# A fused graph network and mixture of experts on one core: second bias moved from TensorE to VectorE, first weights fetched by the sync queue, loops unrolled

## The chip, the core and the metric

The kernel runs on one core of a Trainium2 chip. A core has five engines that run their own instruction streams and wait for each other through semaphores: TensorE (PE; the loads of its stationary operand are shown as PEld), VectorE (DVE), ScalarE (ACT), GpSimd (POOL) and the sync engine (SP), which here only issues DMA transfers. Matmul results land in PSUM, in eight banks; all else lives in SBUF or in DRAM. The metric is the device time of one execution in microseconds (us). Less is better.

## What is computed

```python
x = x + gnn(layernorm(x), adj, ...)      # 8 graphs of 1024 nodes, 128 wide, 3 layers with a GRU cell
x = x + ffn(layernorm(x), ...)           # 8192 tokens, 8 experts, each token goes to its best 2

gate_scores = x @ Wg + bg
mask = one_hot(top_k(gate_scores, 2)).sum(-2)
h = gelu(einsum('td,edh->teh', xf, W1) + b1)     # 128 -> 256 for each expert
y = einsum('teh,ehd->ted', h, W2) + b2           # 256 -> 128
out = einsum('ted,te->td', y, mask)              # sum of the two experts of a token
```

All arrays are float32. The kernel computes an expert only for the tokens that chose it.

## The kernel before

**Two stages.** `graphs` works through the 8 graphs, and beside it normalises, scores and routes the tokens of finished graphs: GpSimd scatters each token's row to two places of a DRAM buffer `sorted_x`, one region of it for each expert. `experts` then works through 46 tiles of 512 sorted rows. Graphs 0 to 4 make round 0 with 27 tiles (0 to 26), graphs 5 to 7 make round 1 with 19 (27 to 45). Every float32 operand is split into a high and a low part, so that three TensorE products give a float32 result.

**A tile of the expert stage** passes through the engines in three steps of a software pipeline, `step(n)`. On TensorE, step n transposes tile n+2 into bank `XT` (L1425), multiplies tile n+1 by the first weights into `U` (L1436, six matmuls) and tile n by the second weights into two banks `Y[0]`, `Y[1]` (L1454, eight matmuls each; each bank holds 2 x 128 rows times the high and the low part of the second weights). The second bias enters `Y` through a matmul of its own ahead of each eight (L1447, an operand of two rows, `b2_all` and `ones_r`). On ScalarE, step n copies the low half of `Y` to `ylo` (L1299, tile n-1), makes `xT_hi` (L1305, tile n+2), the two gelus (L1312) and `g_hi` (L1316, tile n+1). On VectorE, step n adds `Y` and `ylo` into `yo` (L1355, tile n-1), makes `xT_lo` (L1360, tile n+2), copies bias and first weights of the tile's expert into `bias1` and `w1` (L1364, L1365, tile n+2), and makes `g_lo` (L1371, L1373, tile n+1). The number of the tile's expert is read from the table `tab_e` into a register of each engine that needs it (`values_load`, L1361, L1440). SP loads tile n+3 into `xg` (L1203) and stores `yo` of tile n-1 to `sorted_y` (L1210).

**Work hung into certain steps.** Graph 7 is routed while the first tiles run: VectorE gets `route.residual` at the end of steps -1 and 0, `route.norm` at 1, `compare`, `break_ties`, `select` at 8, 9, 10, `places` at 12, and the table of round 1 (`plan.first_tiles`, `plan.rows`) at 13 and 15. After `places` GpSimd scatters graph 7. SP waits for that scatter at step 18, then zero-fills the ends of the regions (`plan.pad`, two fills in each of steps 18 to 21).

**Gathering.** When all tiles of a round are stored, GpSimd gathers, graph by graph, the two result rows of each token into one of two buffers `got` (L1287, 16 gathers for a graph, 128 in all). The row numbers `y_rows` come from `result_rows`, seven rounds of small GpSimd operations. VectorE adds the pair and the residual (`total`, L1405 and L1407, three parts for a graph), ScalarE's queue stores the graph. The gather of graph q waits until `total` of graph q-2 is through:

```python
need(pool, summed, PARTS * (q - 1))
```

`total` of graph q is placed in the program: from step `SUM_AT` on one part after each step, `PERIOD` steps for a graph, as long as whole periods fit (`SUMS_IN_STEPS`), and for all other graphs after the last step. Before: `SUM_AT` 32, `PERIOD` 4, so graphs 0, 1 and 2 are summed within the steps and 3 to 7 behind them.

**Loops.** In `graphs` the body `pair` handles two graphs. Pairs 0 and 3 are written out, pairs 1 and 2 are a hardware loop of two passes. In `experts` the first 16 and the last steps are written out, and those between are loops over two steps.

Of the kernel before, what the change touches and what calls it, by code (L numbers as in the profile page):

```python
# [6 lines left out]
I32 = mybir.dt.int32  # L7
# [39 lines left out]
RS = SPARE + max(TILES) * CH  # L47
# [282 lines left out]
class Plan:  # L330
# [94 lines left out]
    def rows(self, dve, r):  # L425
# [20 lines left out]
        nc.vector.tensor_scalar(self.tab_x[:, at], row_of[:, 0:NT], float(SPARE), None, ALU.min)  # L446
# [4 lines left out]
    def spare(self, sp):  # L451

        sp.wait_ge(self.made, 1)
        for r in range(ROUNDS):
            sp.dma_start(self.sorted_x[r][SPARE:SPARE + CH, :].rearrange("(p t) d -> p t d", p=P),
                         self.zeros[:, :, :].to_broadcast([P, CT, P])).then_inc(self.padded, 16)
# [9 lines left out]
class Weights:  # L466
# [3 lines left out]
    def __init__(self, nc, sem, W1, W2, stage, first_a):  # L470
# [11 lines left out]
        self.high = sem("w_high")  # L482

# [4 lines left out]
    def split_first(self, dve):  # L488
        dve.wait_ge(self.w1_in, 16)
        self.nc.vector.tensor_copy(self.w1[:, :, 0:HC * P], self.w1_raw).then_inc(self.high, 1)  # L490
        dve.wait_ge(self.high, 1)
        self.nc.vector.tensor_tensor(self.w1[:, :, HC * P:2 * HC * P], self.w1_raw, f32(self.w1[:, :, 0:HC * P]), ALU.subtract)
# [585 lines left out]
def experts(nc, weights, b1, b2, out, bank, x2, ident, sorted_x, sorted_y, route, plan, sem):  # L1078
# [5 lines left out]
    tab_e, tab_x, unused = plan.tab_e, plan.tab_x, plan.unused  # L1084
    with ExitStack() as ctx:
# [10 lines left out]
        b2_raw = sb("b2_raw", [2, E, P])  # L1096
        w1_all, w2_all = weights.w1, weights.w2
        b1_all = sb("b1_all", [P, E, HC])
        b2_hi = sb("b2_hi", [2, E, P], R32)
        b2_all = sb("b2_all", [2, E, 2, P], R32)  # L1100
        b2_zero = sb("b2_zero", [2, E, P])
        is_low = sb("is_low", [2, 1])
        ones_f = sb("ones_f", [2, P])
        ones_r = sb("ones_r", [2, P], R32)
# [4 lines left out]
        row_in = sb("row_in", [P, B * T * TOP])  # L1109
        row_out = sb("row_out", [P, B * T * TOP])  # L1110
        row_less = sb("row_less", [P, B * T * TOP])
        y_rows = sb("y_rows", [P, B, T, TOP], I32)
# [6 lines left out]
        ylo = [sb(f"ylo{h}", [P, 2, P]) for h in range(2)]  # L1119
# [5 lines left out]
        made = sem("made")  # L1125
# [3 lines left out]
        row_step = sem("row_step")  # L1129
        y_rows_made = sem("y_rows_made")  # L1130
# [4 lines left out]
        w1_set = sem("w1_set")  # L1135
# [5 lines left out]
        y_low = sem("y_low")  # L1141
# [10 lines left out]
        ROUTED = 16  # L1152


        PART_TILES = (3, 3, 2)
        PARTS = len(PART_TILES)
        PERIOD = PARTS + 1
        SUM_AT = (FIRST_TILE[1] + 6) // 2 * 2
        SUMS_IN_STEPS = (M + 1 - SUM_AT) // PERIOD
        LOOP_END = (M - 4) // 2 * 2  # L1160

        def of(table, m):
            return table[0:1, m:m + 1] if isinstance(m, int) else table[0:1, bass.ds(m, 1)]

        def there(m):
            return not isinstance(m, int) or 0 <= m < M

        def evens(m, p):

            return 2 * (m // 2) if not isinstance(m, int) else m - p  # L1170

        def loop(eng, step, summing=None):

            end = LOOP_END if summing is None else SUM_AT
            for n in range(-3, ROUTED):
                step(n, n % 2)
            with eng.Fori(ROUTED // 2, end // 2) as i:
                for k in range(2):
                    step(2 * i + k, k)
            for n in range(end, M + 1):  # L1180
                step(n, n % 2)
                q, part = divmod(n - SUM_AT, PERIOD)
                if summing is not None and q < SUMS_IN_STEPS:
                    summing(q, part)
            if summing is not None:
                for q in range(SUMS_IN_STEPS, B):
                    for part in range(PERIOD):
                        summing(q, part)

        @block.sync  # L1190
        def _(sp):
            sp.dma_start(b_raw[:, :], b1.rearrange("e (c j) -> (e c) j", j=P)).then_inc(b_in, 16)
            for i in range(2):
                sp.dma_start(b2_raw[i:i + 1, :, :], b2.rearrange("(o e) d -> o e d", o=1)).then_inc(b_in, 16)

            def step(n, k, r_in, r_out):
                m = n + 3
                if there(m):
                    p = 1 - k
                    need(sp, xt_full, m - 1)  # L1200
                    sp.sem_inc(e_passed, 1)
                    row = nc.values_load(of(tab_x, m), engines=[mybir.EngineType.SP], min_val=0, max_val=SPARE)
                    sp.dma_start(xg[p][:, :, :], sorted_x[r_in][bass.ds(row, CH), :].rearrange("(p t) d -> p t d", p=P)).then_inc(x_in[p], 16)  # L1203
                m = n - 1
                if there(m):
                    p = 1 - k
                    sp.wait_ge(yo_made, 2 * m + 2)
                    at = m - FIRST_TILE[r_out]
                    dst = sorted_y[r_out][CH * at:CH * at + CH, :] if isinstance(m, int) else sorted_y[r_out][bass.ds(CH * at, CH), :]
                    sp.dma_start(dst.rearrange("(p t) d -> p t d", p=P), yo[p][:, :, :]).then_inc(y_stored[p], 16)  # L1210

            for n in range(-3, ROUTED):
                step(n, n % 2, 0, 0)
            begin = ROUTED
            for r in range(1, ROUNDS):
                first = FIRST_TILE[r]

                pad_at = (first - 8) // 2 * 2
                if begin < pad_at:
                    with sp.Fori(begin // 2, pad_at // 2) as i:  # L1220
# [272 lines left out]
```

## Time and profile before

| | |
|---|---|
| median of 3 runs | 826.02 us (825.59 to 827.17) |
| profiled execution: span from first to last instruction | 825.5 us |
| TensorE busy | 683.1 us (83%) |
| VectorE busy | 572.5 us (69%) |
| GpSimd busy | 404.7 us (49%) |
| ScalarE busy | 399.1 us (48%) |
| first and last bias matmul (L1447) | 506.1 us, 735.9 us |
| first and last gather (L1287) | 648.9 us, 816.2 us |

The profiled execution is one run with the hardware profiler on. Its span is read as a time axis: the graph stage takes it up to about 480 us, the expert tiles from about 490 to 738 us, and what is left is gathering. Busy shares are means over all of these stages.

### The profile page before, as it was taken

Reading aid. Unit: us, or ns where it says so; the run is one execution under the profiler, and the core shown is the slowest. Engines: PE = TensorE matmul, PEld = TensorE weight load, DVE = VectorE, ACT = ScalarE, POOL = GpSimd, SP = SyncE. Lnnn points to the kernel's source line nnn. Section 1 sums busy time; section 2 is a strip of 40 time slices with the busy share of each in tenths; the row PEclk is TensorE's granted clock in tenths of the full one; section 3 lists DMA queues with packets and bytes.
Section 4 is the critical chain, followed back from the end, with each engine's and each line's share of the span. In section 5 each row is a group of like instructions: output and inputs, shape, how many; then the busy total and the mean of one; then the engine's idle time right before and its main releaser. Section 6 shows DMA issues by size and latency. Waiting matters only on the chain. (4 is left out here: it accounts for less than half of the span.)

```text
span 825.5 us, 12769 instructions
## 1 busy us (share of the span) xinstructions
PE 683.1 (83%) x3459; PEld 539.5 (65%) x3460; DVE 572.5 (69%) x1299; ACT 399.1 (48%) x733; POOL 404.7 (49%) x416
## 2 busy tenths in 40 slices
PE   3899999999997999999999928999999999970000
PEld 2677887787786887777877716677777777750000
DVE  4578878879887879888788756667766677751111
ACT  2345373373472463643733416877777777740000
POOL 3023132554662663655546623500770477777764
PEclk9999999999999999999999967999999999995555
DMA  9217222241240141141231412323473456643222
GB/s 309 76 52 223 109 87 92 71 147 40 71 172 27 57 175 41 50 174 53 88 116 52 128 40 77 127 91 104 153 208 110 124 155 176 186 132 100 76 73 60
DMA packets 55125, 90.87 MB, mean 110 GB/s; under 512 B 7306, under 2 KB 28960, under 8 KB 55074
## 3 DMA queue, kind: packets, MB, share of 16 engines
q1 hardware_dynamic: 35124, 67.66, 24.6%
q0 software_dynamic: 8192, 16.79, 7.0%
q10 hardware_dynamic: 11758, 5.84, 2.6%
q8 instruction: 19, 0.31, 0.2%
q14 instruction: 32, 0.26, 0.1%
HBM read 60.91 MB, written 29.36 MB: 109 GB/s over the span
## 5 line engine op out<-in xcount | busy, mean ns | idle before, releaser
L202 POOL DMA_INDIRECT sorted_x<-xr,rows_now x128 | 135.4, 1058 | 87.2 <-DVEq L329 51.2
L1287 POOL DMA_INDIRECT got<-sorted_y,y_rows x128 | 127.7, 998 | 72.6 <-issue 39.3
L712 POOL TENSOR_TENSOR zh<-zt,hT 128x512 f32<-128x512 f32 x48 | 63.9, 1331 | 197.0 <-ACT zt L803 197.0
L987 PE MATMUL bank<-A,hN_hi 128*128 128x512 f32 x384 | 154.6, 403 | 0.0
L987 PE MATMUL bank<-A,hN_lo 128*128 128x512 f32 x384 | 151.5, 395 | 0.0
L1454 PE MATMUL bank<-A,g_hi 128*128 x368 | 100.0, 306 | 0.0
L1454 PE MATMUL bank<-A,g_lo 128*128 x368 | 90.2, 280 | 0.0
L791 ACT ACTIVATE ag_hi<-bank 128x512 fp32r<-128x512 f32 x48 | 28.6, 596 | 115.3 <-PE bank L987 115.3
L1454 PEld LDWEIGHTS bank<-A,g_hi 128*128 128x128 f32 x368 | 69.2, 188 | 22.8 <-issue 22.8
L987 PEld LDWEIGHTS bank<-A,hN_hi 128*128 128x128 f32 x384 | 72.6, 189 | 17.2 <-DVE hN_lo L877 1.9
L987 PEld LDWEIGHTS bank<-A,hN_lo 128*128 128x128 f32 x384 | 72.6, 189 | 15.4
L1436 PE MATMUL bank<-xT_hi,w 128*128 128x512 f32 x184 | 70.9, 426 | 0.0
L1454 PEld LDWEIGHTS bank<-A,g_lo 128*128 128x128 f32 x368 | 69.5, 189 | 0.0
L1312 ACT ACTIVATE g<-bank,bias 128x512 f32<-128x512 f32 x92 | 62.6, 688 | 5.8 <-PE bank L1436 1.6
L996 PE MATMUL bank<-ag_hi,wi_hi 128*128 128x512 f32 x144 | 59.6, 414 | 6.2 <-DVE ag_lo L897 6.2
L996 PE MATMUL bank<-hT_hi,wh_hi 128*128 128x512 f32 x144 | 59.7, 415 | 5.0 <-DVE hT_lo L837 2.1
L801 ACT ACTIVATE rt<-bank,brz 128x512 f32<-128x512 f32 x48 | 33.2, 691 | 59.7 <-PE bank L996 59.1
L831 DVE TENSOR_SCALAR A<-stage 128x1024 fp32r<-128x1024 int32 x64 | 61.1, 988 | 0.0
L1405 DVE TENSOR_TENSOR fo<-got 128x384 f32<-128x384 f32 (+1 forms) x24 | 12.4, 517 | 69.5 <-DMA got<-sorted_y,y_rows 69.5
L1299 ACT ACTIVATE ylo<-bank 128x256 f32<-128x256 f32 x92 | 34.8, 380 | 51.1 <-PE bank L1454 49.9
L897 DVE TENSOR_TENSOR ag_lo<-bank,ag_hi 128x512 fp32r<-128x512 f32 x48 | 32.6, 689 | 37.5 <-ACT ag_hi L791 36.0
L996 PE MATMUL bank<-ag_hi,wi_lo 128*128 128x512 f32 x144 | 57.8, 401 | 0.0
(190 smaller groups left out, 1518.9 us busy)
## 6 DMA issues: line engine op xcount, KB each, us to landing
stage<-in_adj_dram SPq DMA_DIRECT2D x64, 512.0 KB, 3.8
xg<-sorted_x SPq DMA_DIRECT2D x46, 256.0 KB, 2.7
sorted_y<-yo SPq DMA_DIRECT2D x46, 256.0 KB, 2.1
sorted_x<-zeros SPq DMA_DIRECT2D x18, 256.0 KB, 2.6
out_dram<-fo ACTq DMA_DIRECT2D x8, 512.0 KB
sorted_x<-xr,rows_now POOLq DMA_INDIRECT x128, 2.4
got<-sorted_y,y_rows POOLq DMA_INDIRECT x128
x<-in_x_dram ACTq DMA_DIRECT2D x2, 512.0 KB, 7.3
```

The costliest lines, as they stand in the source:

```text
L202: self.nc.gpsimd.indirect_dma_start(out=self.sorted_x[round_of(b)], out_offset=bass.IndirectOffsetOnAxis(ap=self.rows_now[:, t, k:k + 1].b ...
L712: nc.gpsimd.tensor_tensor(zh[c][:, :], zt[c][:, :], hidden(l, hT)[:, c, :], ALU.mult).then_inc(zh_done, 1)
L801: nc.scalar.activation(rt[c][:, :], R[:, :], ACT.Sigmoid, bias=brz[:, 0:1]).then_inc(r_done, 1)
L831: nc.vector.tensor_scalar(A[half][:, t, :], stage[:, t % STG, :], 0, None, ALU.not_equal).then_inc(a_made, 1)
L897: nc.vector.tensor_tensor(ag_lo[c][:, :], AG[c][:, :], f32(ag_hi[c][:, :]), ALU.subtract).then_inc(ag_los, 1)
L987: ins = nc.tensor.matmul(AG[c][:, :], h[:, t, :], A[g][:, t, CH * c:CH * c + CH], start=(t == 0 and h is hidden(l, hN_hi)), stop=(t == T - ...
L996: ins = nc.tensor.matmul(dst[:, :], w, r, start=(start and i == 0), stop=(stop and i == 2))
L1287: nc.gpsimd.indirect_dma_start(out=got[p][:, t, j, :], out_offset=None, in_=sorted_y[r], in_offset=bass.IndirectOffsetOnAxis(ap=y_rows[:, ...
L1299: nc.scalar.activation(ylo[h][:, :, :], Y[h][:, :].rearrange("p (t s d) -> p t s d", t=2, s=2)[:, :, 1, :], ACT.Copy).then_inc(y_low, 1)
L1312: nc.scalar.activation(g[p][c][:, :], U[2 * p + c][:, :], ACT.Gelu, bias=bias1[p][:, c:c + 1]).then_inc(g_made, 1)
L1436: ins = nc.tensor.matmul(U[2 * p + c][:, :], w, r[p][:, :], start=(i == 0), stop=(i == 2))
L1454: ins = nc.tensor.matmul(Y[h][:, 2 * P * t:2 * P * t + 2 * P], gh[k][c][:, rows], w2_all[:, bass.ds(e, 1), c, :, :].rearrange("p o s d -> ...
```

## The change

In the expert stage: the bias matmuls are gone from TensorE, and the low halves of `Y` are no longer copied by ScalarE. VectorE adds `b2_all` (now held in all 128 partitions) to the low half, `yb`, and then `yb` to the high half, `yo`. The copies of `w1` and `bias1` are gone from VectorE: SP issues them as two DMA transfers for each tile, from SBUF to SBUF (128 pieces of 2 KB, and 128 pieces of 8 bytes). `result_rows` moves from GpSimd to VectorE, as one wide operation in place of seven rounds, at the end of steps 10 (round 0) and 17 (round 1). `total` is placed from step 36 with period 6, so only graph 0 is summed within the steps. SP's pads start at step 19. All loops, that of `graphs` too, are written out. SP fetches nothing in `experts` until the first bias is in place (`b_taken`). The zero rows that unused tiles read become seven tiles of their own, filled in the graph stage.

```diff
-            pair(0)
-            with eng.Fori(1, B // 2 - 1) as it:
+            for it in range(B // 2):
                 pair(it)
-            pair(B // 2 - 1)
...
-        PERIOD = PARTS + 1
-        SUM_AT = (FIRST_TILE[1] + 6) // 2 * 2
+        PERIOD = 6
+        SUM_AT = 36
         SUMS_IN_STEPS = (M + 1 - SUM_AT) // PERIOD
-        LOOP_END = (M - 4) // 2 * 2
+        TABLES = {13: (1, True, False), 15: (1, False, True)}
+        ROWS = {10: 0, 17: 1}
+        STEPS = range(-3, M + 1)
...
+            sp.wait_ge(weights.low, 1)
+            sp.wait_ge(b_taken, 1)
+            def weights_in(m):
+                k = m % 2
+                e = nc.values_load(of(tab_e, m), engines=[mybir.EngineType.SP], min_val=0, max_val=E - 1)
+                need(sp, g_made, 2 * m - 2)
+                sp.sem_inc(e_passed, 1)
+                sp.dma_start(f32(w1[k][:, :]), f32(w1_all[:, bass.ds(e, 1), :].rearrange("p o c -> p (o c)"))).then_inc(w1_in[k], 16)
+                sp.dma_start(bias1[k][:, :], b1_all[:, bass.ds(e, 1), :].rearrange("p o c -> p (o c)")).then_inc(w1_in[k], 16)
...
-                    for h in range(2):
-                        act.wait_ge(down, 2 * m + h + 1)
-                        need(act, yo_made, 2 * m + h - 1)
-                        nc.scalar.activation(ylo[h][:, :, :], Y[h][:, :].rearrange("p (t s d) -> p t s d", t=2, s=2)[:, :, 1, :],
-                                             ACT.Copy).then_inc(y_low, 1)
...
+                    e = nc.values_load(of(tab_e, m), engines=[mybir.EngineType.DVE], min_val=0, max_val=E - 1)
                     for h in range(2):
-                        dve.wait_ge(y_low, 2 * m + h + 1)
+                        dve.wait_ge(down, 2 * m + h + 1)
+                        y = Y[h][:, :].rearrange("p (t s d) -> p t s d", t=2, s=2)
+                        nc.vector.tensor_tensor(yb[h][:, :, :], y[:, :, 1, :], b2_all[:, bass.ds(e, 1), :].to_broadcast([P, 2, P]),
+                                                ALU.add).then_inc(y_biased, 1)
+                    need(dve, y_stored[p], 16 * (m // 2))
+                    for h in range(2):
+                        dve.wait_ge(y_biased, 2 * m + h + 1)
+                        y = Y[h][:, :].rearrange("p (t s d) -> p t s d", t=2, s=2)
+                        nc.vector.tensor_tensor(yo[p][:, 2 * h:2 * h + 2, :], y[:, :, 0, :], yb[h][:, :, :], ALU.add).then_inc(yo_made, 1)
...
-                    pe.wait_ge(w1_set, m + 1)
+                    pe.wait_ge(w1_in[p], 32 * (m // 2 + 1))
...
                     for h in range(2):
                         need(pe, yo_made, 2 * m + h - 1)
                         pe.sem_inc(e_passed, 1)
-                        nc.tensor.matmul(Y[h][:, :].rearrange("p (t w) -> p t w", t=2), ones_r[:, :],
-                                         b2_all[:, bass.ds(e, 1), :, :].rearrange("p o s d -> p o (s d)").to_broadcast([2, 2, 2 * P]),
-                                         start=True, stop=False)
```

How the instructions stand on VectorE for one tile in the middle of the expert stage, before. `bank5` and `bank6` are `Y[0]` and `Y[1]`, `bank4` is `XT`; TENSOR_LOAD reads the expert's number, and an ISA row is an address or a wait that depends on a register.

```order
L1355 TENSOR_TENSOR yo1<-bank5,ylo0 128x256 [waits y_stored1,y_low]
L1355 TENSOR_TENSOR yo1<-bank6,ylo1 128x256 [waits y_low]
L1360 TENSOR_TENSOR xT_lo0<-bank4,xT_hi0 128x512 [waits x_hi]
L1361 TENSOR_LOAD tab_e
L1361 ISA x2
L1364 ISA [waits g_made]
L1364 COPY bias1_0<-b1_all 128x2
L1365 ISA
L1365 COPY w1_0<-A0 128x512
L1371 TENSOR_TENSOR g_lo10<-g10,g_hi10 128x512 [waits down,g_his0]
L1373 TENSOR_TENSOR g_lo11<-g11,g_hi11 128x512 [waits g_his1]
```

The same stretch on VectorE in the changed program:

```order
L1325 TENSOR_LOAD tab_e
L1325 ISA x2
L1329 ISA [waits down]
L1329 TENSOR_TENSOR yb0<-bank5,b2_all 128x256
L1329 TENSOR_TENSOR yb1<-bank6,b2_all 128x256 [waits down]
L1335 TENSOR_TENSOR yo0<-bank5,yb0 128x256 [waits y_biased,y_stored0]
L1335 TENSOR_TENSOR yo0<-bank6,yb1 128x256 [waits y_biased]
L1340 TENSOR_TENSOR xT_lo1<-bank4,xT_hi1 128x512 [waits x_hi]
L1346 TENSOR_TENSOR g_lo00<-g00,g_hi00 128x512 [waits down,g_his0]
L1348 TENSOR_TENSOR g_lo01<-g01,g_hi01 128x512 [waits g_his1]
```

The load of the expert's number has moved from behind `xT_lo` to the front of the adds; there are four adds of 256 elements where there were two, and the two copies are gone.

SP for one tile in the same stretch, in the changed program. Before, only its first four rows and its last stood there (L1202, L1203, L1210).

```order
L1197 TENSOR_LOAD tab_x [waits xt_full]
L1197 ISA x2
L1198 ISA
L1198 DMA xg0<-sorted_x0 128x512
L1183 TENSOR_LOAD tab_e
L1183 ISA x2
L1186 ISA [waits g_made]
L1186 DMA w1_1<-A0 128x512
L1187 ISA
L1187 DMA bias1_1<-b1_all 128x2
L1207 DMA sorted_y0<-yo0 128x512 [waits yo_made]
```

The two new transfers and the second register load stand between the load of `xg` and the store of `yo`.

VectorE at the end of the steps, in the changed program: `got1` and `fo1` are first those of graph 1. Before, the first rows of this kind behind the last tile's adds were those of graph 3.

```order
L1335 TENSOR_TENSOR yo1<-bank5,yb0 128x256 [waits y_biased,y_stored1]
L1335 TENSOR_TENSOR yo1<-bank6,yb1 128x256 [waits y_biased]
L1383 TENSOR_TENSOR fo1<-got1 128x384 [waits got_in1]
L1385 TENSOR_TENSOR fo1<-fo1,x2 128x384 [waits summed]
L1383 TENSOR_TENSOR fo1<-got1 128x384
L1385 TENSOR_TENSOR fo1<-fo1,x2 128x384 [waits summed]
L1383 TENSOR_TENSOR fo1<-got1 128x256
L1385 TENSOR_TENSOR fo1<-fo1,x2 128x256 [waits summed]
```

The sums of graphs 1 and 2 have moved from within steps 36 to 42 to behind the last step.

## Rows read from the trace of the kernel before

**Rows 1.** Page, busy tenths in 40 slices of the span: TensorE and GpSimd.

```profile
PE   3899999999997999999999928999999999970000
POOL 3023132554662663655546623500770477777764
```

**Rows 2.** Instructions of one line, L1447: count, ns min/median/max, first and last start.

```profile
L1447 PE MATMUL bank<-b_all,ones_r x92: 485/497/791, 506.1 to 735.9; 2*128 x92
```

**Rows 3.** Timeline of one tile: start us, us, engine, line, operation, idle before.

```profile
621.73 0.40 PE L1436 MATMUL bank<-xT_hi,w 128*128 128x512 f32 x1
...
622.05 0.18 PEld L1447 LDWEIGHTS bank<-b_all,ones_r 2*128 2x128 f32 x1 [0.36 <-issue]
...
622.48 0.19 PEld L1454 LDWEIGHTS bank<-A,g_hi 128*128 128x128 f32 x1 [0.25 <-issue]
...
623.29 0.19 PEld L1454 LDWEIGHTS bank<-A,g_lo 128*128 128x128 f32 x1
...
624.03 0.19 PEld L1454 LDWEIGHTS bank<-A,g_hi 128*128 128x128 f32 x1 [0.24 <-issue]
...
624.20 0.68 DVE L1373 TENSOR_TENSOR g_lo<-g,g_hi 128x512 fp32r<-128x512 f32 x1
...
624.80 0.42 DVE L1355 TENSOR_TENSOR yo<-bank,ylo 128x256 f32<-128x256 f32 x1
...
627.00 0.18 PEld L1447 LDWEIGHTS bank<-b_all,ones_r 2*128 2x128 f32 x1 [0.36 <-issue]
```

**Rows 4.** Timeline of VectorE around step 12.

```profile
569.95 0.69 DVE L1360 TENSOR_TENSOR xT_lo<-bank,xT_hi 128x512 fp32r<-128x512 f32 x1 [0.52 <-ACT xT_hi L1305]
570.80 0.17 DVE L1364 COPY bias<-b_all 128x2 f32 x1 [0.16 <-ACT g L1312]
...
573.16 0.23 DVE L300 TENSOR_SCALAR offset<-offset,keep_count 128x8 f32<-128x8 f32 x1
...
575.28 0.76 DVE L1355 TENSOR_TENSOR yo<-bank,ylo 128x256 f32<-128x256 f32 x2 [0.24 <-DVE slots L325]
```

**Rows 5.** Timeline of VectorE, first steps of the expert stage.

```profile
491.14 0.17 DVE L1338 COPY b_all<-bank 128x16 f32<-128x16 f32 x1 [0.17 <-DVE slots L325]
...
492.70 1.27 DVE L1344 SCALAR_TENSOR_TENSOR b_all<-b_hi,is_low,b_raw 2x1024 fp32r<-2x1024 f32 x1
...
513.92 1.63 DVE L232 BATCH_NORM_STATS2 r_st<-x 128x6 f32<-128x128 f32 x8
...
516.54 0.74 DVE L1355 TENSOR_TENSOR yo<-bank,ylo 128x256 f32<-128x256 f32 x2
```

**Rows 6.** Timeline of SP, first two pads.

```profile
599.42 1.93 SPq L462 DMA_DIRECT2D sorted_x<-zeros  x2
```

**Rows 7.** Page, DMA issues: engine, count, KB each, median us to landing.

```profile
xg<-sorted_x SPq DMA_DIRECT2D x46, 256.0 KB, 2.7
sorted_y<-yo SPq DMA_DIRECT2D x46, 256.0 KB, 2.1
```

**Rows 8.** Timeline of VectorE at the second pass of the graph loop.

```profile
254.46 1.65 DVE L232 BATCH_NORM_STATS2 stats<-x 128x6 f32 x8 [3.03 <-issue]
```

**Rows 9.** Timeline of TensorE, one matmul that comes once in a graph.

```profile
251.47 0.20 PE L178 MATMUL bank<-sel_bf,earlier 128*128 128x72 bf16 x1 [0.63 <-DVE sel L292]
...
312.36 0.20 PE L178 MATMUL bank<-sel_bf,earlier 128*128 128x72 bf16 x1 [0.72 <-DVE sel L292]
...
368.59 0.21 PE L178 MATMUL bank<-sel_bf,earlier 128*128 128x72 bf16 x1 [0.56 <-DVE sel_bf L291]
```

**Rows 10.** Timeline of VectorE, last add of a tile and last part of graph 3's sum.

```profile
737.97 0.42 DVE L1355 TENSOR_TENSOR yo<-bank,ylo 128x256 f32<-128x256 f32 x1 [1.14 <-ACT ylo L1299]
...
740.43 0.42 DVE L1405 TENSOR_TENSOR fo<-got 128x256 f32<-128x256 f32 x1
```

**Rows 11.** Timeline of GpSimd, the 49th of 128 gathers, the first of graph 3.

```profile
712.51 0.94 POOL L1287 DMA_INDIRECT got<-sorted_y,y_rows  x1 [0.30 <-issue]
```

More of the change, by code:

```diff
@@ L46 @@
 SPARE = E * REG
-RS = SPARE + max(TILES) * CH
+RS = SPARE + (E - 1) * CH
 def round_of(b):
@@ L1118, in experts @@
         g_lo = [[sb(f"g_lo{i}{c}", [P, CH], R32) for c in range(HC)] for i in range(2)]
-        ylo = [sb(f"ylo{h}", [P, 2, P]) for h in range(2)]
+        yb = [sb(f"yb{h}", [P, 2, P]) for h in range(2)]
         yo = [sb(f"yo{i}", [P, CT, P]) for i in range(2)]
@@ L1134, in experts @@
         x_lo = sem("x_lo")
-        w1_set = sem("w1_set")
+        w1_in = [sem(f"w1_set{i}") for i in range(2)]
+        y_biased = sem("y_biased")
         u_full = sem("u_full")
@@ L1150, in experts, with round_at, part_after @@
         block = ctx.enter_context(nc.Block())
-        ROUTED = 16
         PART_TILES = (3, 3, 2)
         PARTS = len(PART_TILES)
-        PERIOD = PARTS + 1
-        SUM_AT = (FIRST_TILE[1] + 6) // 2 * 2
+        PERIOD = 6
+        SUM_AT = 36
         SUMS_IN_STEPS = (M + 1 - SUM_AT) // PERIOD
-        LOOP_END = (M - 4) // 2 * 2
+        TABLES = {13: (1, True, False), 15: (1, False, True)}
+        ROWS = {10: 0, 17: 1}
+        STEPS = range(-3, M + 1)
         def of(table, m):
-            return table[0:1, m:m + 1] if isinstance(m, int) else table[0:1, bass.ds(m, 1)]
+            return table[0:1, m:m + 1]
         def there(m):
[L1166 to L1188, printed above, removed]
+            return 0 <= m < M
+        def round_at(m):
+            return sum(m >= f for f in FIRST_TILE[1:ROUNDS])
+        def part_after(n):
+            q, part = divmod(n - SUM_AT, PERIOD)
+            return (q, part) if 0 <= q < SUMS_IN_STEPS and part <= PARTS else None
         @block.sync
@@ L1204, in step @@
                 m = n - 1
                 if there(m):
-                    p = 1 - k
+                    r = round_at(m)
                     sp.wait_ge(yo_made, 2 * m + 2)
[L1208 to L1220, printed above, removed]
-                        for k in range(2):
-                            step(2 * i + k, k, r - 1, r - 1)
-                sp.wait_ge(plan.tab_done, r + 1)
-                sp.sem_inc(e_passed, 1)
-                sp.wait_ge(route.scattered, 16 * TOP * T * FIRST_GRAPH[r + 1])
-                sp.sem_inc(e_passed, 1)
-                end = (first + 3) // 2 * 2
-                for n in range(pad_at, end):
-                    if n < pad_at + E // 2:
-                        plan.pad(sp, r, 2 * (n - pad_at), 2 * (n - pad_at) + 2)
-                    if n == first - 3:
-                        sp.wait_ge(plan.padded, 16 * (ROUNDS + E * (r + 1)))
-                    step(n, n % 2, r if n + 3 >= first else r - 1, r if n - 1 >= first else r - 1)
-                begin = end
@@ L1407, in total @@
                 nc.vector.tensor_tensor(fo[p][:, t, :], fo[p][:, t, :], x2[:, T * q + first:T * q + first + n, :], ALU.add).then_inc(fo_made, 1)
-            loop(dve, step, total)
+            for n in STEPS:
+                step(n)
+                at = part_after(n)
+                if at and at[1] < PARTS:
+                    total(*at)
+            for q in range(SUMS_IN_STEPS, B):
+                for part in range(PARTS):
+                    total(q, part)
         @block.tensor
```

264 lines of the change are left out of this document (136 added, 128 removed).

## The prediction

> **What bounds the kernel now.** I read the page's slices first. TensorE is busy at nine tenths from the second slice to three or four before the end; behind it GpSimd works alone [rows 1]. So there are two bounds, one behind the other: TensorE to the last tile, then GpSimd's gathers. The reader should see in the slices that work taken from TensorE helps only if the gathers start earlier by as much.
>
> Next the timeline of one tile. The same bias matmul comes back after 4.95 us (622.05, 627.00), and TensorE has only short gaps marked "issue" [rows 3]. VectorE adds the finished half tile at 624.80 and is through at 625.22, while TensorE wants that bank again at 627.00. So 1.8 us of cover lies over whatever is hung in ahead of VectorE's adds. First and last bias matmul are 229.8 us apart [rows 2]: 45 steps of 4.95 and a few stalls.
>
> Last the end. The last tile's add ends at 738.4 (737.97 + 0.42) [rows 10]. The first gather of graph 3 starts at 712.51 [rows 11], 25.9 before that add, and from there to the end of the span it is 113.0. Graph 3 did not wait for its buffer, because graph 1 had been summed within the steps.
>
> **The change part by part.** All is set against the profiled execution, 825.5 us; the median of the runs, 826.0, is 0.5 more, and I add that at the end.
>
> *Pace of a tile.* TensorE alone: the first bias matmul holds it from 622.05 to 622.48 (0.43), the second from 623.41 (623.29 and one spacing of 0.12) to 624.03 (0.62) [rows 3]. 4.95 less these is 3.90, and 3.54 if the gap of 0.36 ahead of the first goes too. But a round trip through VectorE now is as long. The last first-layer matmul of a tile ends at 622.13 and VectorE starts the second `g_lo` at 624.20, 2.07 later [rows 3]. Behind it stands the load of the expert's number: today a copy behind such a load starts 0.85 after the instruction ahead of it (569.95, 570.80) although that one takes 0.69 [rows 4]. Then two `yb` and the first `yo`: a pair of such adds takes 0.76, so one follows another after 0.34, and the last takes 0.42 [rows 4]. The `yb` is not on this trace; its shape and operands are those of `yo`, so I price it the same (bounds 0.27, if only its 256 elements at the rate of the 512-wide add count, and 0.42). That is 2.07 + 0.85 + 0.68 + 0.42 = 4.0 until the bank is free. From there TensorE does sixteen second-layer matmuls, four transposes and six first-layer matmuls: today 622.48 to 627.08 (622.13 + 4.95), less the 0.62 of the bias, 3.98. The trip serves two steps, so the pace is (4.0 + 3.98) / 2 = 4.0, with 0.1 for two semaphores (estimate) 4.05. It is longer than TensorE's own 3.90, so VectorE's trip sets it. 45 steps x 0.90: **-40.5**. The copies that leave ScalarE are off this trip, the `w1` copies too.
>
> *Cover gone.* With the trip as the bound, what is hung in ahead of the adds is paid in full, where 1.8 of it was free; a piece in the very next step hides behind the delay that the first left (steps 9, 13, 37). `norm` 2.6 (513.92 to 516.54) [rows 5] and `places` 2.1 (573.16 to 575.28) [rows 4] cost 1.8 more each, and the table at step 15, as many small operations as `places`, too. `compare` has two operations of 512 elements, 0.68 each [rows 3], and a small one: 1.4. `residual` is one such: 0.6. At step 10 `select` (0.9) now has `result_rows` behind it: three operations of 560 elements, 0.74 each by the 0.68 of 512, and two small ones, 2.7; together 3.6. At step 17, with 336 elements, 1.9. Two parts of graph 0's sum: 1.9. Together **+14.8** (bounds 6, if half the cover stays, and 17).
>
> *Sync queue.* A tile needs two register loads and four issues. Two pads take 1.93 with one load between them [rows 6]; with 0.85 for the load an issue is 0.54. So at most 2 x 0.85 + 4 x 0.54 = 3.9 for a tile: it fits into 4.05. With two pads more (2.8) it is 6.7 in steps 19 to 22, 2.6 too long in each, 10 in all, of which the queue's lead of a tile and a half takes some: **+3.5** (0 to 8). What queues behind the pads is `xg`, then `w1`, and TensorE waits for both.
>
> *Start.* SP now fetches the first tile after `b_taken`, done at 491.3 [rows 5]: a load of 0.85 and 2.7 to landing [rows 7], 3.6 later than today. Today VectorE prepares the second bias until 493.97 [rows 5], some 0.6 past the first tile's `xT_hi`; that goes: **+3.0** (2 to 4).
>
> *Unrolled graph loop.* One matmul that comes once in a graph shows its length: 60.9 us from 251.47 to 312.36, 56.2 to 368.59 [rows 9]. The long one begins with the second pass of the loop, where VectorE idles 3.03 us for nothing that the profile shows [rows 8], and nowhere else so. I take the difference, **-4.7** (-3.0, the idle alone, to -7, if entry and passes cost too). The larger zero fill of the graph stage lies beside TensorE's work there, and nobody waits for it before the stage ends; if it did, its price is that of more transfers of the kind in [rows 7].
>
> *End.* Graph 3's gather now waits for graph 1's sum, which stands behind the last tile's adds. Today graph 3's sum, in the same place, has its last waited-for add done at 740.85 [rows 10], 2.5 after the last tile. So the first of the last 80 gathers starts 2.8 behind the last add (with the usual 0.30 ahead of a gather), where today it starts 25.9 ahead of it: +28.7, less 1 (estimate) because graphs 3 and 4 are then gathered with no tiles beside them: **+27.7** (26 to 29). What GpSimd saves by losing `result_rows` lies in front of a wait for the tiles and gives nothing.
>
> Sum: -40.5 + 14.8 + 3.5 + 3.0 - 4.7 + 27.7 = **+3.8**: 829.3, in terms of the median **829.8**.
>
> **A rule against the new transfers.** The last thing TensorE waits for in a tile's weights is the bias transfer, 128 pieces of 8 bytes. Transfers of 256 KB land 2.1 to 2.7 after their issue [rows 7]; by the prices above SP issues the bias of tile n+4 3.3 after tile n's adds (store, two loads, two issues: 3 x 0.54 + 2 x 0.85), and TensorE begins that tile's first-layer matmuls 6.1 after those adds (three paces, 12.15, less 4.4 of trip gone by then and 1.65 of matmuls). That leaves 2.8 for the landing: just in time, and the sum stands. The Trainium skill, page "DMA: Bandwidth & Descriptors", section Specifications, says that pieces under 512 bytes do not run at line rate, because the engine reads, modifies and writes. No row here shows 8-byte pieces, and the page gives no price; by that rule a landing of twice 2.1 is thinkable, which is the second rival below and would give 850 in place of 829.8.
>
> **Rivals.**
>
> *TensorE sets the pace (faster).* If the load of the expert's number hides behind the second `g_lo`, the trip is 0.25 shorter, 3.9, and TensorE's 3.54 to 3.90 counts; at 3.75 the tiles save 13.5 more and each of eight insertions has 0.3 of cover: 814. For it: the load is a sequencer's work and hides wherever VectorE is behind. Against: after a wait it begins only with the instruction ahead, as in [rows 4]. It turns the sign at a pace of about 3.93; half of it gives 822.
>
> *Weights late (slower).* If the bias lands after 4.2 in place of 2.8, 1.4 is spread over three steps, a pace of 4.5: +20, 850. It decides from a landing of 2.8.
>
> *Unrolling gives nothing (slower).* If the 3.03 is a wait that the trace doesn't name and not the jump: 834.5.
>
> *The bias matmul is no cost.* If TensorE's gaps around it are the address registers' and stay (0.36 and 0.25 of each tile), TensorE's pace is 4.4 and the end +19: 845.
>
> **How the numbers follow.** Chances: the forecast 0.42 (824 to 834), TensorE's pace in whole or half 0.33, weights late 0.12, unrolling nothing 0.08, gaps stay 0.05. The likeliest is 829.8, of the forecast. Its own range is 821 to 838 from the bounds of the terms; with the half of the first rival and the near side of the slow ones the range is 816 to 841. A measurement of this kernel tells about 0.2% (1.65 us) from no change. Faster takes the first rival; the forecast lies on the slower side of that line with its larger part and inside it with the rest: faster 0.34, same 0.18, slower 0.48.
>
> **What would show it.** Right: second-layer matmuls of a tile 4.0 to 4.1 apart, VectorE with no idle ahead of `yb` but for the load, TensorE waiting for `yo`; stalls of the size of the insertions at steps 1, 8, 10, 12, 15, 17; last add near 714; GpSimd idle between graph 2 and graph 3 until VectorE's sum behind the last tile; then 80 gathers and about 115 us to the end. Wrong: a pace under 3.93, TensorE waiting for `w1` in steady tiles, graph stage no shorter, or graph 3 gathered before the last tile.

## The result, and the profile after

The change made the kernel slower: 840.2 us (median of 5, 839.2 to 846.5) against 826.0, a ratio of 1.018 (95% interval 1.0154 to 1.0207). The forecast was 829.8, on the slower side. The measured time lies inside the stated range of 816 to 841 by only 0.8, and the forecast +3.8 is about a fourth of the measured +14.2. The profiled execution's span is 844.8; a second one of the same kernel (run `again` below) has 839.6, nearer to the median, and stretches are accounted in that one. A tile is dated by its first `yo` add on VectorE. So dated, against the trace of the kernel before, tile 0 comes 3.5 us earlier (505.82 for 509.27), the 45 steps from tile 0 to tile 45 are 8.7 shorter (218.48 for 227.14), the last tile's adds are 1.2 shorter, and what follows them is 27.5 longer: +14.1 in all.

Page of the changed kernel, busy tenths in 40 slices and TensorE's granted clock (answers to [rows 1]):

```profile
PE   3899999999999999999998268977779889400000
POOL 3022132564655646646466134007001756377764
PEclk9999999999999999999999659988999999855555
```

TensorE is no longer at nine tenths through the tiles, its clock has dents there that the kernel before has not, and GpSimd, busy to seven tenths in each slice once it gathers in the kernel before, drops to 5 and 3 between gathers.

Timeline of a steady tile, VectorE and TensorE (answers to [rows 3]):

```profile
657.56 0.76 DVE L1329 TENSOR_TENSOR yb<-bank,b_all 128x256 f32<-128x256 f32 x2
658.23 0.74 DVE L1335 TENSOR_TENSOR yo<-bank,yb 128x256 f32<-128x256 f32 x2
...
658.89 0.19 PEld L1438 LDWEIGHTS bank<-A,g_hi 128*128 128x128 f32 x1 [0.28 <-issue]
...
660.33 0.69 DVE L1346 TENSOR_TENSOR g_lo<-g,g_hi 128x512 fp32r<-128x512 f32 x1 [0.75 <-ACT g_hi L1266]
...
660.94 0.69 DVE L1348 TENSOR_TENSOR g_lo<-g,g_hi 128x512 fp32r<-128x512 f32 x1
...
661.60 0.76 DVE L1329 TENSOR_TENSOR yb<-bank,b_all 128x256 f32<-128x256 f32 x2
```

The tile comes back after 4.04 us, and TensorE's second layer begins behind the first `yo` add (the pair starts at 658.23, TensorE at 658.89): the forecast pace of 4.05, set by VectorE's trip. So the loss is not there. It is in stalls, which here means time that a tile takes over that pace. VectorE and TensorE around step 11:

```profile
556.85 0.24 DVE L1319 TENSOR_TENSOR y_rows<-row_in,row_gone 128x80 int32<-128x80 f32 x1
557.60 0.76 DVE L1329 TENSOR_TENSOR yb<-bank,b_all 128x256 f32<-128x256 f32 x2 [0.51 <-issue]
558.27 0.74 DVE L1335 TENSOR_TENSOR yo<-bank,yb 128x256 f32<-128x256 f32 x2
558.93 0.29 PEld L1438 LDWEIGHTS bank<-A,g_hi 128*128 128x128 f32 x1 [4.29 <-issue]
...
559.32 0.33 PEld L1438 LDWEIGHTS bank<-A,g_hi 128*128 128x128 f32 x1
...
565.87 0.19 PEld L1438 LDWEIGHTS bank<-A,g_hi 128*128 128x128 f32 x1
```

TensorE waited 4.29 us for `yo` behind `select` and `result_rows`, and when it went on, a weight load took 0.33 where it takes 0.19. The granted clock in stretches of tiles, changed kernel (us, then busy time and count of PE, PEld, DVE, ACT, POOL, then clock, DMA share, GB/s):

```profile
514.00:517.00 3.00, 3.00 (x15) 3.00 (x15) 2.01 (x4) 3.00 (x8) 2.26 (x2) 0.50 0.55 176
550.00:558.00 8.00, 4.90 (x30) 3.79 (x28) 6.89 (x17) 5.54 (x10) 0.00 (x0) 1.00 0.40 139
558.20:564.90 6.70, 5.96 (x32) 5.68 (x33) 4.34 (x11) 0.60 (x1) 0.00 (x0) 0.50 0.39 129
571.90:578.50 6.60, 5.98 (x24) 5.70 (x25) 5.34 (x19) 0.63 (x2) 5.01 (x6) 0.50 0.52 170
609.40:612.60 3.20, 3.20 (x11) 2.62 (x10) 0.00 (x0) 1.41 (x3) 0.00 (x0) 0.50 0.65 180
```

The clock is full ahead of the wait of step 11 and half, 1.2 GHz, behind it; so too behind the waits of steps 2 and 13, and in step 20 behind two shorter ones (TensorE's weight loads wait 1.35 us for `xg` at 607.26 and 1.41 for the bias at 609.09). In the kernel before it is 1.00 from 553 us to the last tile, as in these two of its windows:

```profile
553.00:566.00 13.00, 13.00 (x75) 9.90 (x74) 11.21 (x28) 9.54 (x18) 0.00 (x0) 1.00 0.28 95
566.00:580.00 14.00, 13.68 (x89) 10.79 (x89) 10.86 (x37) 9.71 (x20) 3.28 (x3) 1.00 0.33 110
```

The prediction left the clock out. The Trainium skill, page "TensorE: Matmul & The Clock Gate", section "Why this matters for your kernels", warns of idle gaps between bursts of matmuls, behind which the clock is down. The trace agrees at step 11 (0.50 behind a wait of 4.29 us); that the length of a gap does not decide it alone is shown in the last section.

The sync queue and TensorE in the steps with pads (SPq is the issuing; answers to [rows 6]):

```profile
608.26 2.00 SPq L462 DMA_DIRECT2D sorted_x<-zeros  x2
611.09 0.35 SPq L1198 DMA_DIRECT2D xg<-sorted_x  x1
...
614.95 2.00 SPq L462 DMA_DIRECT2D sorted_x<-zeros  x2
617.79 0.35 SPq L1198 DMA_DIRECT2D xg<-sorted_x  x1
...
620.78 0.31 PEld L1411 LDWEIGHTS bank<-ident,xg 128*128 128x128 f32 x3 [2.52 <-DMA xg<-sorted_x]
...
621.65 2.00 SPq L462 DMA_DIRECT2D sorted_x<-zeros  x2
```

The fills come 6.69 and 6.70 us apart, the 6.7 of the forecast, and TensorE waits for `xg` in two steps by over 2 us (the other one at 627.26, 2.11). The queue's lead took little of it.

The end (VectorE and GpSimd; the 733.40 is the 49th gather, which answers to [rows 11]):

```profile
729.42 0.74 DVE L1335 TENSOR_TENSOR yo<-bank,yb 128x256 f32<-128x256 f32 x2
...
732.20 0.42 DVE L1383 TENSOR_TENSOR fo<-got 128x256 f32<-128x256 f32 x1
...
733.40 0.96 POOL L1243 DMA_INDIRECT got<-sorted_y,y_rows  x1 [11.43 <-DVE fo L1383]
```

GpSimd idled 11.43 us until graph 1 was summed behind the last tile. From the end of the last add to the end of the span it is 114.6 here, 87.1 before: +27.5.

### The profile page after: what moved, and what is told of

It is laid out like the page before. It is cut to its first block and busy times, and to the rows that moved or that the text cites. A ratio compares the mean times of both kernels' runs of the same rounds, so it can differ in the third digit from the quotient of the medians.

```text
span 844.8 us, 11582 instructions
## 1 busy us (share of the span) xinstructions
PE 646.6 (77%) x3367; PEld 533.4 (63%) x3367; DVE 575.6 (68%) x1305; ACT 368.9 (44%) x641; POOL 383.3 (45%) x379
## 5 line engine op out<-in xcount | busy, mean ns | idle before, releaser
L1438 PE MATMUL bank<-A,g_hi 128*128 x368 | 98.3, 301 | 22.1 <-issue 19.5
L1438 PE MATMUL bank<-A,g_lo 128*128 x368 | 95.3, 293 | 0.0
L1438 PEld LDWEIGHTS bank<-A,g_hi 128*128 128x128 f32 x368 | 73.9, 201 | 33.8 <-issue 32.7
L1422 PE MATMUL bank<-xT_hi,w 128*128 128x512 f32 x184 | 74.1, 445 | 7.3 <-DMA bias<-b_all 7.1
L1438 PEld LDWEIGHTS bank<-A,g_lo 128*128 128x128 f32 x368 | 74.0, 201 | 0.9
L1255 ACT ACTIVATE xT_hi<-bank 128x512 fp32r<-128x512 f32 x46 | 27.5, 598 | 87.6 <-PE bank L1411 87.5
L1346 DVE TENSOR_TENSOR g_lo<-g,g_hi 128x512 fp32r<-128x512 f32 x46 | 31.8, 690 | 45.6 <-ACT g_hi L1266 45.4
L830 DVE TENSOR_SCALAR A<-stage 128x1024 fp32r<-128x1024 int32 x64 | 60.9, 986 | 0.0
L995 PE MATMUL bank<-hT_hi,wh_lo 128*128 128x512 f32 x144 | 58.0, 403 | 0.0
```

What stands on the lines that cost most here:

```text
L830: nc.vector.tensor_scalar(A[half][:, t, :], stage[:, t % STG, :], 0, None, ALU.not_equal).then_inc(a_made, 1)
L995: ins = nc.tensor.matmul(dst[:, :], w, r, start=(start and i == 0), stop=(stop and i == 2))
L1346: nc.vector.tensor_tensor(g_lo[p][0][:, :], g[p][0][:, :], f32(g_hi[p][0][:, :]), ALU.subtract).then_inc(g_los, 1)
L1422: ins = nc.tensor.matmul(U[2 * p + c][:, :], w, r[p][:, :], start=(i == 0), stop=(i == 2))
L1438: ins = nc.tensor.matmul(Y[h][:, 2 * P * t:2 * P * t + 2 * P], gh[k][c][:, rows], w2_all[:, bass.ds(e, 1), c, :, :].rearrange("p o s d -> ...
```

## The experiments

Times are medians; ratios are to the kernel before on the same chip, with 95% intervals. The changed kernel is compared by `again`, 841.8. The runs were made on three chips, where the kernel before had 826.4 (`again`, `sums`, `fill`, `graph_loop`), 826.6 (`fill_more`, `start`, `no_bias_dma`, `pads_spread`) and 827.6 (`pads_pool`, `rows_pool`, `best`), so a difference of times across chips is uncertain by about 1 us. Spans of single executions differ by 2 to 3 us in the graph stage, ahead of most of these edits, so tiles are compared over stretches.

**`again`**: no edit.

> The changed kernel once more, unedited, because its profiled execution (span 844.8 us) is some 6 us longer than its others (spans 837.4 to 839.5). If half clock and late transfers in the tiles belong to the kernel, the trace shows again 15 to 25 us at half clock between 505 and 735 us (23.9 in the first trace, in steps 2, 11, 13, 20 and 31 or so; none in the kernel before) and the time is 839 to 842. If they were an accident of one execution, less than 7 us at half clock remain.

841.8 us, 1.0194 (1.0171 to 1.0217). The trace has the four half-clock stretches shown above again, 20.4 us in all. The fifth of the first trace, at 664, is not there, nor the wait of 2.53 for a late bias ahead of it: that one event makes most of the 5 us between the spans (it comes again in the trace of `start`, a wait of 2.61). The 45 steps take 218.5 us: 182.3 of pace at 4.05 and 36.2 of stalls.

**`sums`**

```diff
-        PERIOD = 6
-        SUM_AT = 36
+        PERIOD = 5
+        SUM_AT = 32
```

> The changed kernel with the sums placed from step 32 with period 5, so that graphs 0, 1 and 2 are summed within the steps. Theory: graph 3's gather no longer waits for a sum behind the last tile, GpSimd gathers all 128 in one piece from the storing of tile 26 (650 us in the first trace), 128 x 1.31 and 9 behind: about 827 less what the tiles up to 26 vary, so 822 to 827, 13 to 18 less than the changed kernel. Of the 27.5 that the late sums cost only this much comes back, because the gathers themselves then set the end. Rival 1: VectorE's waits for gathers within the steps stall the tiles and eat it: 832 or more. Rival 2: the end isn't set by that wait: 840.

825.5 us, 0.9987 (0.9965 to 1.0010): the End term goes, and the theory's number holds. All gathers of this kernel (count, ns min/median/max, first and last start):

```profile
L1243 POOL DMA_INDIRECT got<-sorted_y,y_rows x128: 940/944/1455, 649.2 to 815.2; - x128
```

From the first gather to the end it is 175.3 us, 176.6 in the kernel before (648.9 to 825.5). Its last tile is 10.6 later than in `again`, since VectorE waits for gathers within the steps, and that costs nothing: with the sums in the steps the end is set by the storing of tile 26, which is at the same place in all three kernels (its adds at 644.6 before, 645.1 in `again`, 645.0 here). So what tiles 27 to 45 save is worth nothing there.

**`fill`** and **`fill_more`**: TensorE has something to do while it waits.

```diff
+        FILL = {2: 16, 9: 14, 11: 30, 13: 22}
...
                     pe.wait_ge(g_los, 2 * m + 2)
+                    for i in range(FILL.get(n, 0)):
+                        nc.tensor.matmul(U[2 * k][:, 0:2 * P], g_hi[k][0][:, 0:P], w2_all[:, 0, 0, :, :].rearrange("p s d -> p (s d)"),
+                                         start=True, stop=True)
```

> The changed kernel with idle-time matmuls on TensorE: 16, 14, 30 and 22 matmuls of 256 columns, whose results nobody reads, in steps 2, 9, 11 and 13, between the first-layer and the second-layer matmuls, where TensorE waits for VectorE's adds behind norm, compare, select with result_rows, and places. Theory: the stalls cost twice, once as idle time and once because the granted clock falls to half behind them; with TensorE busy the stretches at half clock near 514, 558 and 572 us (3.4, 6.8 and 6.8 us in the first trace) go, and half of each is gained: 5 to 8 us, 832 to 835. Rival: half clock there is hidden, since VectorE sets the pace: 839 to 841. If the added matmuls outlast the waits they fill: 841 to 844.

840.7 us, 1.0169 (1.0143 to 1.0194): by the time alone, the rival. But tile 13 comes 4.0 us earlier than in `again`, and the half clock at 514 and 558 is gone; it came anew at 574, 588 and 598 us, behind waits of 2.40, 3.38 and 3.09 that were not filled, and by tile 18 nothing was left. Therefore:

> As the run fill, with the added matmuls also in steps 14, 16 and 18 (14, 24 and 22 of them). In the run fill, tile 13 was 4.3 us earlier than in the changed kernel and half clock near 514 and 558 us was gone, but it came anew behind the unfilled waits of steps 14, 16 and 18 (574, 588 and 598 us, 3.4 each) and by tile 19 all but 0.3 was lost. Theory: with those waits filled no half clock is left between 505 and 600 us and the 4.3 are kept: 836 to 838 against 841.8 of the unedited kernel on the same day. Rival: the 4.3 are lost again at steps 14 to 18 whatever the clock, because VectorE's insertions or GpSimd's scatter of graph 7 (for which SP waits) set the pace there: 840 to 842.

836.1 us, 1.0116 (1.0078 to 1.0154). Windows of `fill_more`:

```profile
505.00:553.00 48.00, 46.23 (x328) 42.10 (x327) 38.72 (x97) 34.12 (x61) 10.65 (x10) 1.00 0.53 173
553.00:566.00 13.00, 12.48 (x99) 11.48 (x98) 10.31 (x31) 6.03 (x10) 1.79 (x2) 1.00 0.39 128
566.00:580.00 14.00, 13.66 (x98) 12.63 (x97) 10.83 (x33) 8.17 (x14) 10.64 (x12) 1.00 0.67 217
580.00:605.00 25.00, 22.49 (x159) 20.38 (x157) 17.86 (x40) 12.92 (x22) 3.77 (x4) 1.00 0.52 165
```

The clock is full up to 605. From tile 0 to tile 18 it takes 92.2 us in place of 96.5, so 4.3 of the stalls went with the half clock. 1.3 of it lies in tiles 1 to 7, where `start` and `rows_pool` have no half clock either, without any filling, so that part may be chance; 3.0 lies in tiles 8 to 18. Of the 5.8 in the time some 3 lie in the graph stage, ahead of the edit, and 2.1 of the 4.3 is lost again behind tile 24, where TensorE waits 4.7 us for the bias (six times; in `again` 1.9, four times).

**`graph_loop`**: the kernel before with the loop over pairs written out.

```diff
-            pair(0)
-            with eng.Fori(1, B // 2 - 1) as it:
+            for it in range(B // 2):
                 pair(it)
-            pair(B // 2 - 1)
```

> The kernel before with only the loop over pairs of graphs written out. The prediction's step: -4.7, 821.3. By the trace of the changed kernel, whose graph stage ends 7.0 earlier (and whose graphs each take 55.4 to 55.7 where they took 55.7 to 60.9): -7, 819. Rival: the shorter stage there is owed to other parts of the change (the larger zero fill, fewer GpSimd operations), or what it gains is lost behind it: -3 or less, 823 to 826.

818.2 us, 0.9918 (0.9891 to 0.9945): -8.2, nearer to the larger number, and alone it beats both kernels. Its first tile is 6.6 earlier and tile 26 7.3. In the changed kernel the matmul of [rows 9] comes at 249.38, 305.04 and 360.41, 55.7 and 55.4 apart where it was 60.9 and 56.2. In `graph_loop` it comes at 249.71, 305.44 and 360.81, the same 55.7 and 55.4 apart. So the shorter stage is owed to the loop and not to the larger zero fill, which this run does not have. Besides the jump most graphs lost 0.1 to 1.4 each, among them the first, which is written out in both, and the last took 1.2 more; why is open.

**`start`**

```diff
-            sp.wait_ge(weights.low, 1)
-            sp.wait_ge(b_taken, 1)
...
                 if there(m):
+                    if m == 0:
+                        sp.wait_ge(weights.low, 1)
+                        sp.wait_ge(b_taken, 1)
                     weights_in(m)
```

> The changed kernel with the sync queue's wait for the first bias moved from ahead of everything to ahead of the first fetch of weights, so that the first two tiles of rows are fetched earlier. Prediction's price of the start: 3.0. The weights still wait, and TensorE with them: from the trace the first tile's weights can be issued about 2.3 us earlier than now, so 2 to 3 of it goes: 838.5 to 840 against 841.8. Rival: the first tiles wait for VectorE's last routing and for the split of the second weights anyway: 841 to 842.

838.0 us, 1.0133 (1.0092 to 1.0175): -3.9. Tile 0 is 3.6 earlier than in `again`; TensorE's first-layer matmuls begin 2.6 earlier (488.71 for 491.32), though VectorE's first copy of the stage is 0.7 later (484.82 for 484.13). Counted from that copy the edit gives 3.3 at these matmuls. At tile 0 it is 4.2, but there `rows_pool`, where nothing of the start was edited, gains 0.7 too.

**`no_bias_dma`**

```diff
-                sp.dma_start(bias1[k][:, :], b1_all[:, bass.ds(e, 1), :].rearrange("p o c -> p (o c)")).then_inc(w1_in[k], 16)
...
-                        nc.scalar.activation(g[p][c][:, :], U[2 * p + c][:, :], ACT.Gelu, bias=bias1[p][:, c:c + 1]).then_inc(g_made, 1)
+                        nc.scalar.activation(g[p][c][:, :], U[2 * p + c][:, :], ACT.Gelu, bias=b1_all[:, 0, c:c + 1]).then_inc(g_made, 1)
...
-                    pe.wait_ge(w1_in[p], 32 * (m // 2 + 1))
+                    pe.wait_ge(w1_in[p], 16 * (m // 2 + 1))
```

> The changed kernel without the transfer of the first bias for each tile: ScalarE takes the bias of expert 0 for every tile, so the selection of the first bias is left out. Prediction: the transfer's landing is just in time, so steady tiles stay at their pace; only the sync queue has 0.54 less to issue in each of the pads' steps: 1 to 3 us, 839 to 841 against 841.8. Rival (weights late, by pieces of 8 bytes): TensorE's waits for the bias (10 us in 12 tiles in the first trace) go in whole: 830 to 834.

835.4 us, 1.0096 (1.0066 to 1.0127), between the two. TensorE's waits for weights in the tiles (total us, times, longest), in `again`:

```profile
PEld bank L1422 <- DMA bias<-b_all: 6.2, 10, 1.5
```

and without the transfer:

```profile
PEld bank L1421 <- DMA w<-A: 1.6, 4, 0.5
```

So the bias is the late one, not `w1`. But the 45 steps take only 2.6 less (215.9), 1.8 of it in tiles 25 to 45. Another 2.0 lie ahead of tile 0, in the graph stage, and the last 1.8 of the 6.4 is not assigned.

**`pads_spread`** and **`pads_pool`**: the pads in seven steps, and the pads on another queue.

```diff
-                    k = n - (FIRST_TILE[r] - 8)
+                    k = n - (FIRST_TILE[r] - 10)
...
-                    if 0 <= k < E // 2:
-                        plan.pad(sp, r, 2 * k, 2 * k + 2)
+                    if 0 <= k < E - 1:
+                        plan.pad(sp, r, k + 1 if k else 0, k + 2)
```

> The changed kernel with the eight zero fills of the pads spread: two in step 17, where the queue waits for the scatter anyway, and one in each of steps 18 to 23, in place of two in each of steps 19 to 22. Prediction's price of the pads: 3.5 us, so 837 to 838 if all of it goes. By the traces of the changed kernel the six tiles 19 to 24 take 34.5 us where six steady ones take 24.3; if that is the sync queue's 6.7 us a step, one fill a step (5.3) gives back most: 6 to 8 us, 833 to 836. Rival: TensorE waits there for transfers that are slow in landing, not for their issue: 840 to 842.

842.9 us, 1.0195 (1.0165 to 1.0225). Tiles 19 to 24 did lose 4.0 us of stall, but tile 18 came 9.3 us behind tile 17 in place of 3.2: the queue now waited in step 17 for a scatter that was not through, and `xg` stood behind it. The edit moved a wait and decides nothing.

On the other queue (GpSimd pads behind its scatter of graph 7):

```diff
-                    if 0 <= k < E // 2:
-                        plan.pad(sp, r, 2 * k, 2 * k + 2)
...
             route.scatter(pool, B - 1, 1, 0, T)
+            for r in range(1, ROUNDS):
...
+                plan.pad(pool, r, 0, E)
```

> The changed kernel with the eight zero fills of round 1's pads issued by GpSimd behind its last scatter, in place of the sync queue in steps 19 to 22. Prediction's price of the pads: 3.5. By the traces of the changed kernel the queue needs 6.7 us in each of four steps, and tiles 19 to 24 take 34.5 us where six steady ones take 24.3, so theory: 7 to 10 us go, 832 to 835 against 841.8. The run pads_spread, which put the queue's wait for the scatter two steps earlier and moved the delay to tile 18, doesn't tell them apart. Rival: with the queue free the tiles 19 to 24 still wait for transfers, because the fills and the tiles' transfers share the DMA engines, or half clock comes elsewhere: 838 to 842.

834.0 us, 1.0090 (1.0060 to 1.0120): -7.9. Tiles 19 to 24 have 2.2 us of stall in place of 10.5, and the waits for `xg` in the tiles went from 6.2 us (four times) to

```profile
PEld bank L1410 <- DMA xg<-sorted_x: 0.7, 2, 0.5
```

The half clock at 609 is gone too, so the 8.3 are the queue's and what the clock made of it.

**`rows_pool`**

```diff
-        ROWS = {10: 0, 17: 1}
+        ROWS = {}
...
+            for r in range(ROUNDS):
+                result_rows(r)
```

> The changed kernel with result_rows back on GpSimd, as in the kernel before, so that VectorE has nothing behind select in step 10 and nothing in step 17. Prediction's prices: 2.7 and 1.9, in sum 4.6, so about 837 against 841.8. With half clock behind the wait of step 11 gone too (6.8 us at 558 in the changed kernel's trace): up to 3.4 more, 834. Rival: the insertions lie under a wait that is there anyway (TensorE's, or the sync queue's for the scatter in step 19): 840 to 842.

831.5 us, 1.0060 (1.0039 to 1.0082): -10.4, where the two insertions were priced at 4.6. From tile 7 to tile 18 the kernel takes 56.4 us in place of 63.9, so the edit itself gave 7.5: tiles 10 and 17 are 2.8 and 2.6 less behind the tile ahead of them, and tiles 11, 12 and 14, which have no insertion less, 1.5, 1.1 and 1.1; tiles 15 and 18 are 0.6 and 1.2 more. What goes beyond the insertions fits the clock: there is no half clock at 558 in this trace, and of the second stretch only 566 to 569.5 is left. Another 2.1 is gone in tiles 1 to 7, where nothing was edited; the half clock of step 2 is not there in this execution.

**`best`**: `sums`, `start`, `pads_pool`, `rows_pool` and the filling of steps 2, 9, 11, 13, 14 and 16 together.

> The changed kernel with all that helped together: sums from step 32 with period 5, rows fetched ahead of the wait for the first bias, pads and result_rows on GpSimd, and the added matmuls in steps 2, 9, 11, 13, 14 and 16 (16, 14, 14, 22, 14 and 24). By the single runs tile 26 is stored some 18 us earlier than in the changed kernel (start 3, half clock 5, pads 7, rows 4), and from there the 128 gathers set the end, 179 us in the run sums: 804 to 812, under the kernel before (826.5) and under the one with the graph loop written out alone (818). Rival: GpSimd, which now has pads and result rows ahead of the first gather, or the tiles of round 1 become the bound: 815 to 822.

805.4 us, 0.9740 (0.9719 to 0.9761): 22.3 less than the kernel before. Tile 26 is at 624.1, 20.5 earlier, and GpSimd follows at once:

```profile
628.26 1.09 POOL L1262 DMA_INDIRECT got<-sorted_y,y_rows  x1 [14.39 <-DMA sorted_y<-yo]
```

From there to the end it is 174.5 us, as in `sums`. Windows of `best`:

```profile
505.00:553.00 48.00, 46.96 (x340) 42.62 (x339) 38.77 (x97) 33.95 (x60) 10.76 (x10) 1.00 0.55 178
553.00:566.00 13.00, 12.65 (x90) 11.64 (x89) 9.28 (x34) 7.81 (x13) 4.71 (x5) 1.00 0.52 174
```

## Why the prediction was right in direction and 10 to 12 us short

The time fell inside the range by luck in part. The forecast's own range, from the bounds of its terms, was 821 to 838 and missed it; the 841 came from the near side of the slow rivals, and none of these is what made the kernel slower (the one on late weights comes nearest, with 2.6 of its 20). The place where it went wrong can be read from the stalls over a pace of 4.05, by tiles. The forecast's column is its own terms plus the 4.4 of stalls that the kernel before has over 4.95.

| tiles | forecast | `again` | shown by |
|---|---|---|---|
| 1 to 7 | 4.9 | 4.3 | |
| 8 to 13 | 10.8 | 14.7 | `fill_more` 12.1, `rows_pool` 9.2 |
| 14 to 18 | 3.1 | 4.6 | |
| 19 to 24 | 4.3 | 10.5 | `pads_pool` 2.2 |
| 25 to 45 | -0.3 | 2.1 | `no_bias_dma` 0.3 |
| sum | 22.7 | 36.2 | |

These 13.5 too much, less 1.8 ahead of tile 0, 1.2 at the last tile's adds and 0.2 at the end, are the 10.3 between the forecast span of 829.3 and 839.6.

*Pace of a tile: right in number, with links that were mis-priced and offset each other.* It is 4.04 in the tile shown and 4.0 over tiles 26 to 34 of `again`, and VectorE's trip sets it: TensorE waits for `yo`, by a few tenths. But the load of the expert's number is mostly hidden: in the rows shown `yb` starts 0.66 behind the second `g_lo` (660.94, 661.60), with no idle, where the forecast paid 0.85. This is the condition of the first rival. Its pace (3.93 and less) still did not come. Over tiles 25 to 44 of `again` the second `g_lo` starts 1.89 behind the first layer's last matmul (forecast 2.07), and TensorE starts 0.25 behind the end of `yo`, where the forecast had 0.1 for two semaphores, an estimate with no row behind it. That makes a trip of 1.89 + 0.66 + 0.67 + 0.42 + 0.25 = 3.89, where the forecast had 4.0. TensorE's part is 4.03 for the forecast 3.98 (653.69 to 657.72 in `again`). Half of both is 3.96, which is what `no_bias_dma` has over tiles 26 to 35; in `again` waits for the bias add the rest. The 4.4 of the last rival did not come either.

*Cover gone: the mechanism right, the size short.* The insertions are paid in full, at the steps that were named. The sentence that failed is that what is hung in "is paid in full", as if idle time were the whole price: behind the waits of steps 2, 11 and 13 (3.3 to 4.3 us of its weight loads) TensorE comes back at half clock, and with no cover the slower matmuls are paid as well. Filling the waits gave 4.3 back, 3.0 of it in tiles 8 to 18; `rows_pool` shows that 4.6 of insertions were worth 7.5.

*Sync queue: mis-sized, and the largest miss.* +3.5 was forecast, 8.3 is gone with the pads on another queue, the half clock of step 20 among it. The 6.7 of a step was right, and so was what waits behind the pads; that the queue's lead "takes some" of the 10, enough to leave 3.5, was not. The stalls of tiles 19 to 24 (10.5) and TensorE's waits for `xg` show that it took next to nothing.

*Start: right.* +3.0; VectorE's first copy of the stage comes 7.0 earlier (484.1 for 491.1) and tile 0 only 3.5, so +3.5, and undoing it gave 3.3 at TensorE's first-layer matmuls and 3.9 in the time.

*Unrolled graph loop: right in cause, too small.* -4.7 was the jump alone; -7.0 at the end of the stage, -8.2 as an edit by itself. The bound of -7 was at its edge, since most other graphs got shorter too.

*End: right.* +27.7 against 27.5 in both traces. What the prediction did not see is how little of it could be had back: `sums` gains 16.3, because the gathers behind tile 26 then bind. This bound, tile 26 and 175 us, is that of the kernel before too; with the old sums only what the first 27 tiles save of the 40.5 could have come through to the time.

*The rule on small pieces.* The prediction set the sum by a landing of 2.8, just in time. Behind tile 24 of `again` TensorE waits for the bias four times, by 0.3 to 0.7, so it is just in time or little late; once in the first trace and once in `start`, beside the gathers, it is not (sync queue and TensorE, changed kernel):

```profile
658.26 0.50 SPq L1187 DMA_DIRECT2D bias<-b_all  x1
...
663.85 0.21 PEld L1422 LDWEIGHTS bank<-xT_hi,w 128*128 128x128 f32 x1 [2.53 <-DMA bias<-b_all]
```

5.6 us from issue to use. The rival's 20 us did not come: 2.6 is what leaving the transfer out gave in the tiles. No run varies the size of the pieces, so that they are what makes the bias late is not shown; it is also the last of each tile's three loads to be issued.

What stays open: of the 5.4 too much in tiles 8 to 18 the filling of the waits took out 3.0; the other 2.4 no run singles out. Why the bias is 2.5 late at one tile in two of the traces and not in the others is not known either. Nor is it settled why the executions of one kernel differ by 2 to 3 us in the graph stage.

## What to carry to other kernels

When an edit makes a chain the bound that had cover before, price each thing hung into it twice: as its own time, and as what TensorE loses in clock if it waits there; matmuls that nobody reads, placed in the wait, tell the two apart. Look for the bound behind the bound: here, with the sums within the steps, the gathers start with tile 26 and set the end, so a gain behind that tile was worth nothing (`sums`), and a gain ahead of it came through whole (`best`: tile 26 20.5 earlier, the time 22.3). A queue's lead is not a number to assume: look in the trace how long its oldest transfer has been there before it is used.

## What the runs showed that was not expected

The clock is not lost by the length of a wait alone. In `fill` it fell behind a wait of 2.40 us (at 574), in the changed kernel it stayed full behind one of 2.95 (at 589, in `again`) and one of 3.13 (at 600, in the first trace), and in step 20 it fell behind two waits of 1.35 and 1.41. TensorE's weight loads in `fill` and in `again`:

```profile
574.18 0.28 PEld L1442 LDWEIGHTS bank<-A,g_hi 128*128 128x128 f32 x1 [2.40 <-issue]
```

```profile
589.30 0.19 PEld L1438 LDWEIGHTS bank<-A,g_hi 128*128 128x128 f32 x1 [2.95 <-issue]
```

The load takes 0.28 behind the first and 0.19 behind the second. Taking half clock away at one place let it come at the next (`fill`), so the gain lasted to tile 18 only when all waits up to there were filled. And 142 matmuls that nobody reads brought tile 18 nearer to tile 0 by 4.3 us.
